# Attention operands placed on chip as two fp32r parts in 64-row tiles, maxima taken over two PSUM banks at once

**Profile.** How to read it: one execution, slowest core, us unless ns; L and a number is a source line. 1 busy time by engine, 2 the same in 40 slices (tenths; PEclk the granted TensorE clock), 3 DMA queues, 4 the chain that set the end, 5 groups by cost and what they waited for, 6 DMA issues and landing times. The chain is left out here.

```text
span 467.5 us, 6562 instructions; the slowest of 8 cores (460.1 to 467.5 us)
## 1 busy us (share of the span) xinstructions
PE 391.1 (84%) x2422; PEld 210.3 (45%) x2422; DVE 280.0 (60%) x596; ACT 226.8 (49%) x447; POOL 81.8 (18%) x91
## 2 busy tenths in 40 slices
PE   4403989999999999999998968867999999994772
PEld 1200113233232423333332256545999999993531
DVE  5812999887888788787850004344544455686335
ACT  1210007667667677676678812415555534652332
POOL 6520000001010030601010131223333324222000
PEclk9955558999999999999999969979999999995755
DMA  6135529200000000000000000000000000000000
GB/s 186 44 120 149 158 74 314 63 1 1 1 2 1 1 2 0 3 0 2 2 1 2 1 0 0 2 1 1 1 1 1 1 0 1 1 0 3 0 0 22
DMA packets 9232, 13.64 MB, mean 29 GB/s; under 512 B 2896, under 2 KB 6832, under 8 KB 8496
## 3 DMA queue, kind: packets, MB, share of 16 engines
q1 hardware_dynamic: 8192, 11.52, 8.0%
q10 hardware_dynamic: 1008, 1.71, 1.2%
HBM read 11.32 MB, written 1.84 MB: 28 GB/s over the span
## 5 line engine op out<-in xcount | busy, mean ns | idle before, releaser
L336 ACT ACTIVATE b_probs<-b_score_ps 128x512 f32<-128x512 f32 x256 | 134.8, 606 | 102.6 <-PE b_score_ps L467 102.6
L377 DVE TENSOR_REDUCE b_half_max<-b_max_ps 128x1 f32<-128x512 f32 x256 | 158.3, 682 | 29.7 <-PE b_max_ps L403 29.7
L403 PE MATMUL b_max_ps<-held_k,held_q 96*128 96x512 bf16 x256 | 107.6, 424 | 28.2 <-DMA held_k<-scratch_parts 23.5
L467 PE MATMUL b_score_ps<-held_q,held_k 98*128 98x512 bf16 x256 | 95.7, 387 | 2.5 <-ACT b_probs L336 2.3
L454 PE MATMUL b_out_ps<-b_probs,held_v 128*9 128x512 f32 x512 | 66.9, 595 | 1.5 <-ACT b_outs L321 0.6
L403 PEld LDWEIGHTS b_max_ps<-held_k,held_q 96*128 96x128 bf16 x256 | 25.4, 99 | 74.9 <-DVE b_half_max L377 36.8
L467 PEld LDWEIGHTS b_score_ps<-held_q,held_k 98*128 98x128 bf16 x256 | 25.1, 101 | 70.9 <-ACT b_probs L336 38.8
L301 POOL TENSOR_TENSOR held_attended<-b_outs,b_inverses 128x512 f32<-128x512 f32 x8 | 10.4, 1299 | 228.4 <-ACT b_inverses L327 228.4
L1008 DVE SCALAR_TENSOR_TENSOR d_state<-d_state,held_keep,d_ps 128x512 f32<-128x512 f32 x14 | 10.5, 748 | 30.6 <-PE d_ps L1085 29.6
L847 ACT ACTIVATE d_qkv<-d_ps 128x256 f32<-128x256 f32 x32 | 11.9, 382 | 29.8 <-DVE d_by_sin L920 29.8
L1027 PE MATMUL d_ps<-held_w_high,held_xt_high 128*128 128x512 f32 x48 | 21.5, 448 | 1.1 <-POOLq L817 1.1
(11 more groups left out here) (164 smaller groups left out, 508.1 us busy)
## 6 DMA issues: line engine op xcount, KB each, us to landing
held_q<-scratch_parts SPq DMA_DIRECT2D x12, 192.0 KB
held_k<-scratch_parts SPq DMA_DIRECT2D x12, 192.0 KB
scratch_parts<-a_parts SPq DMA_DIRECT2D x4, 384.0 KB, 2.6
b_wqkv<-in_wqkv SPq DMA_DIRECT2D x1, 1536.0 KB, 9.5
a_xt<-in_xT SPq DMA_DIRECT2D x2, 256.0 KB, 6.7
a_cos<-in_cos ACTq DMA_DIRECT2D x1, 512.0 KB, 7.8
a_sin<-in_sin ACTq DMA_DIRECT2D x1, 512.0 KB, 8.4
held_w<-in_w SPq DMA_DIRECT2D x2, 256.0 KB, 8.2
```

The source lines that it names most:

```text
L336: nc.scalar.activation(probs[:, n % PROBS], score_ps[:, n % BANKS], ACT.Exp, scale=float(1.0 / np.sqrt(np.float32(HD)))).then_inc(probs_re ...
L377: nc.vector.tensor_reduce(half_max[:, u % 2, hh, qb, keys:keys + 1], max_ps[:, m % BANKS], AX.X, ALU.max).then_inc(max_read, 1)
L403: nc.tensor.matmul(max_ps[:, m % BANKS], q[0:PRODUCT_ROWS, j, hh, first:first + P], k_[0:PRODUCT_ROWS, j, hh, keys * N:(keys + 1) * N], st ...
L467: nc.tensor.matmul(score_ps[:, n % BANKS], k_[0:PRODUCT_ROWS + SHIFTS, j, h, kb * P:(kb + 1) * P], q[0:PRODUCT_ROWS + SHIFTS, j, h, half * ...
```

**Starting point.**

| quantity | value |
|---|---|
| median of 3 runs | 468.98 us (467.63 to 469.06) |
| the profiled execution: time, span of its slowest core | 469.33 us, 467.5 us |
| busy share of the span: TensorE, VectorE, ScalarE, GpSimd | 84%, 60%, 49%, 18% |
| 0 to 24 us (projection and split): TensorE, VectorE busy; granted clock | 10.82, 17.70 us; 0.98 |
| 24 to 43 us (store and load of the parts) | 0.01, 1.08 us; 0.50 |
| 43 to 70.3 us (maxima alone) | 26.00, 25.96 us; 0.50 |
| 70.3 to 239.9 us (scores and maxima) | 165.39, 140.69 us; 0.99 |
| 239.9 to 275 us (scores alone, into the next block) | 29.85, 1.09 us; 0.96 |
| 275 to 468 us (the rest of the network) | 158.99, 93.51 us; 0.86 |

**Reference program.**

```python
q = x @ wq.T + bq;  k = x @ wk.T + bk;  v = x @ wv.T + bv      # split into 16 heads of 8
q = q * cos + rotate_half(q) * sin
k = k * cos + rotate_half(k) * sin
scores = jnp.einsum('bhqd,bhkd->bhqk', q, k) / jnp.sqrt(8.)
attn = jax.nn.softmax(scores, axis=-1)
out = jnp.einsum('bhqk,bhkd->bhqd', attn, v)
```

**Change tried.** The block of projection, its store and the loads are gone; q and k stay on chip. Each is split into two fp32r parts (high by ScalarE, low by GpSimd). 0/1 matrices (`place`), built on chip, place the parts of two heads into 2 x 64 rows by two matmuls; ScalarE moves them from PSUM to q and k, keeping one half of the rows in each move. Maximum and score tiles contract 64 rows, at rows 0 to 63 (heads 0, 1) or 64 to 127 (heads 2, 3), in an order in which a score and the maximum tile beside it lie in different halves. Two maximum tiles lie in neighbouring banks, and one VectorE reduction reads both. PSUM: four banks for maxima (3 before), two for scores (3 before). Three of the sixteen placements run before the first maximum, the other thirteen between the maxima that go ahead of the scores. The diff, cut (the removed block, shown above, and semaphores left out):

```diff
-PARTS = 3
-TWO_ONES = 1.0019378662109375
 SHIFTS = 2
-PRODUCT_ROWS = 96
+TERMS = 4
+ROWS = 2 * TERMS * HD
+PAIRS = HEADS // 2
...
-    BANKS = 3
+    BANKS, MAX_BANKS = 2, 4
     LEAD = STEPS + 12
     TURN_AT = 6
     PROBS = 12
     OUT_AT, FLIP_AT, SPREAD_AT = 1, 2, 4
+    QUERY, KEY = 0, 1
+    SIDES = ((KEY, 0), (KEY, 1), (QUERY, 1), (QUERY, 0))
+    PLACED = [(i, j) for j in range(GROUPS) for i in range(3)] + [(3, j) for j in range(GROUPS)]
+    FIRST = 3
+    BETWEEN = [("place", 3), ("place", 4), ("place", 5), ("value", 0), ("place", 6), ("place", 7), ("place", 8), ("value", 1)]
+    BETWEEN += [("place", t) for t in range(9, len(PLACED))]
+    MOVES = [(t, side) for t in range(len(PLACED)) for side in range(2)]
+    SCORE_HEADS, MAX_HEADS = (0, 1, 2, 3), (2, 0, 3, 1)
...
+        early = sb("b_early", [P, 12, N])
...
+        high, low = sb("a_high", [P, len(SIDES), N], F32R), sb("a_low", [P, len(SIDES), N], F32R)
+        place = sb("a_place", [P, 2, 2, GROUPS * P], F32R)
+        unit_rows, kept_rows = sb("a_unit_rows", [P, 2]), sb("a_kept_rows", [P, 2])
+        q, k_ = sb("b_q", [P, PAIRS, SEQ], F32R), sb("b_k", [P, PAIRS, SEQ], F32R)
...
-        half_max, full_max = sb("b_half_max", [P, 2, GH, UQ, 2]), sb("b_full_max", [P, GH, UQ])
-        shift = sb("b_shift", [P, 2, UQ, SHIFTS, GH], BF16)
-        shift_t = sb("b_shift_t", [SHIFTS * GH, 2, N], BF16)
+        probs = early[:]
+        full_max = sb("b_full_max", [P, 2, GH, UQ])
+        shift = sb("b_shift", [P, 2, UQ, SHIFTS, GH], F32R)
+        shift_t = sb("b_shift_t", [SHIFTS * GH, 2, N])
...
             u, i = divmod(m, STEPS)
-            return u, i // (2 * UQ), i // 2 % UQ, i % 2
+            if u == 0:
+                half, i = divmod(i, STEPS // 2)
+                return u, MAX_HEADS[2 * half + i // 2 % 2], i // 4, i % 2
+            return u, MAX_HEADS[i // 2 % GH], i // 2 // GH, i % 2
+        def rows_of(h):
+            return slice(h // 2 * ROWS, h // 2 * ROWS + ROWS)
+        def pair_of(j, h):
+            return 2 * j + h % 2
...
-                    sp.dma_start(q[PRODUCT_ROWS + s:PRODUCT_ROWS + s + 1, j, :, half * N:(half + 1) * N],
-                                 shift_t[s * GH:(s + 1) * GH, u % 2]).then_inc(shift_loaded[u % 2], 16)
-            for j in range(GROUPS):
-                load(j)
+                    for h in range(2):
+                        sp.dma_start(q[(1 - h) * ROWS // 2 + s::ROWS, pair_of(j, h), half * N:(half + 1) * N].bitcast(F32),
+                                     shift_t[s * GH + h:(s + 1) * GH:2, u % 2]).then_inc(shift_loaded[u % 2], 16)
...
+            def take_low(i):
+                pool.wait_ge(high_ready, i + 1)
+                nc.gpsimd.tensor_tensor(low[:, i], turned[:, i], high[:, i].bitcast(F32), ALU.subtract).then_inc(low_ready, 1)
...
+            by_head = identf[:].rearrange("p (d g) -> p g d", g=HEADS)
+            for z, part, slot in ((KEY, 0, 0), (KEY, 0, 2), (KEY, 1, 1), (KEY, 1, 3), (QUERY, 0, 0), (QUERY, 0, 1), (QUERY, 1, 2), (QUERY, 1, 3)):
+                nc.gpsimd.tensor_copy(place[:, z, part].rearrange("p (g r) -> p g r", r=32)[:, :, slot * HD:(slot + 1) * HD],
+                                      by_head).then_inc(place_ready, 1)
+            for i in range(len(SIDES)):
+                take_low(i)
...
+            def take_high(i):
+                act.wait_ge(turned_ready, i + 1)
+                nc.scalar.activation(high[:, i], turned[:, i], ACT.Copy).then_inc(high_ready, 1)
+            def read_placed(t, side):
+                i, j = PLACED[t]
+                z, k = SIDES[i]
+                act.wait_ge(placed, t + 1)
+                if z == KEY:
+                    nc.scalar.activation(k_[:, pair_of(j, side), k * N:(k + 1) * N], score_ps[:, t % BANKS], ACT.Identity,
+                                         bias=unit_rows[:, 1 - side:2 - side], scale=kept_rows[:, side:side + 1]).then_inc(place_read, 1)
+                else:
+                    nc.scalar.activation(q[:, pair_of(j, side), k * N:(k + 1) * N], score_ps[:, t % BANKS], ACT.Copy,
+                                         scale=kept_rows[:, side:side + 1]).then_inc(place_read, 1)
...
+            take_high(0)
+            take_high(1)
+            act.wait_ge(rows_ready, 2)
+            read_placed(*MOVES[0])
+            take_high(2)
+            read_placed(*MOVES[1])
+            take_high(3)
+            for t, side in MOVES[2:2 * FIRST]:
+                read_placed(t, side)
+            for what, n in BETWEEN:
+                if what == "value":
+                    read_value(n)
+                else:
+                    for side in range(2):
+                        read_placed(n, side)
...
+            for i, (z, k) in enumerate(SIDES):
+                at = slice(k * N, (k + 1) * N)
+                plain, other = (max_ps[:, i % 2 * 2], max_ps[:, i % 2 * 2 + 1])
+                dve.wait_ge(angles_loaded[k], 2 * 16)
+                dve.wait_ge(projected, i + 1)
+                nc.vector.scalar_tensor_tensor(out=cos_part[:, i % 2], in0=plain, scalar=bias[:, 2 * z:2 * z + 1],
+                                               in1=cos[:, at], op0=ALU.add, op1=ALU.mult)
+                nc.vector.scalar_tensor_tensor(out=sin_part[:, i % 2], in0=other, scalar=bias[:, 2 * z + 1:2 * z + 2],
+                                               in1=sin[:, at], op0=ALU.add, op1=ALU.mult).then_inc(angled, 1)
+                dve.wait_ge(angled, i + 1)
+                nc.vector.tensor_tensor(turned[:, i], cos_part[:, i % 2], sin_part[:, i % 2], ALU.add).then_inc(turned_ready, 1)
+                if i == 0:
+                    dve.wait_ge(ident_loaded, 16)
+                    by_side = identf[:].rearrange("p (g s r) -> p s g r", g=2, s=2)
+                    nc.vector.tensor_reduce(unit_rows[:], by_side[:, :, :, 0:SHIFTS], AX.XY, ALU.add).then_inc(rows_ready, 1)
+                    nc.vector.tensor_reduce(kept_rows[:], by_side, AX.XY, ALU.add).then_inc(rows_ready, 1)
...
-                dve.wait_ge(max_done, m + 1)
-                nc.vector.tensor_reduce(half_max[:, u % 2, hh, qb, keys:keys + 1], max_ps[:, m % BANKS], AX.X, ALU.max).then_inc(max_read, 1)
+                if keys == 1:
+                    first = (m - 1) % MAX_BANKS
+                    dve.wait_ge(max_done, m + 1)
+                    nc.vector.tensor_reduce(full_max[:, u % 2, hh, qb:qb + 1], max_ps[:, first:first + 2], AX.XY, ALU.max).then_inc(max_read, 1)
...
+            def place_rows(t):
+                i, j = PLACED[t]
+                z = SIDES[i][0]
+                pe.wait_ge(low_ready, i + 1)
+                if t >= BANKS:
+                    pe.wait_ge(place_read, moved(t - BANKS))
+                for part, source in enumerate((high, low)):
+                    last = nc.tensor.matmul(score_ps[:, t % BANKS], place[:, z, part, j * P:(j + 1) * P], source[:, i],
+                                            start=(part == 0), stop=(part == 1))
+                last.then_inc(placed, 1)
...
+                if m == 0:
+                    pe.wait_ge(place_read, 2 * FIRST - 1)
+                elif m == STEPS // 2:
+                    pe.wait_ge(place_read, 2 * FIRST)
+                elif m % STEPS == 0 and u <= GROUPS:
+                    pe.wait_ge(place_read, moved(FIRST * (u + 1) - 1) if u < GROUPS else len(MOVES))
+                if m >= MAX_BANKS:
+                    pe.wait_ge(max_read, (m - MAX_BANKS) // 2 + 1)
+                else:
+                    pe.wait_ge(angled, len(SIDES))
                 first = half * N + qb * P
-                nc.tensor.matmul(max_ps[:, m % BANKS], q[0:PRODUCT_ROWS, j, hh, first:first + P],
-                                 k_[0:PRODUCT_ROWS, j, hh, keys * N:(keys + 1) * N], start=True, stop=True).then_inc(max_done, 1)
+                nc.tensor.matmul(max_ps[:, m % MAX_BANKS], q[rows_of(hh), pair_of(j, hh), first:first + P],
+                                 k_[rows_of(hh), pair_of(j, hh), keys * N:(keys + 1) * N], start=True, stop=True).then_inc(max_done, 1)
...
+            for i in range(len(SIDES)):
+                project(i)
+            pe.wait_ge(place_ready, 2 * TERMS)
+            for t in range(FIRST):
+                place_rows(t)
+            pe.wait_ge(sums_loaded, 16)
             for m in range(LEAD):
                 beside(m)
+                if m % 2 and m // 2 < len(BETWEEN):
+                    what, n = BETWEEN[m // 2]
+                    (place_rows if what == "place" else project_values)(n)
             for u in range(UNITS):
                 j, half = unit_at(u)
-                pe.wait_ge(shift_loaded[u % 2], (u // 2 + 1) * SHIFTS * 16)
+                pe.wait_ge(shift_loaded[u % 2], (u // 2 + 1) * SHIFTS * 2 * 16)
                 for kb in range(CPB):
-                    for h in range(GH):
-                        n = u * STEPS + kb * GH + h
+                    for at, h in enumerate(SCORE_HEADS):
```

(194 more changed lines are left out.)

13 lines of the change are left out of this document (4 added, 9 removed).

**Forecast.** It took TensorE's wait for parts from HBM (until 42.99 us), then a nearly always busy TensorE (70.3 to 239.9 us), as the bounds; 468.98 - 23.5 + 2.5 + 7 gave about 455.5 us, predicted as 456 us, range 441 to 474.

**After the run.** The edit cost 6.8% of the run time.

The kernel became slower: 499.60 us (496.98 to 501.07) against 468.31 us beside it, 1.068 times (95% interval 1.065 to 1.071). Ratios are of executions that no disturbance of a die lengthened.

A forecast was written before the change was run, and what follows sets the result against it.

The forecast's parts named there:

- First maximum at 19.5 us, 23.5 us gained: Start of the kernel: TensorE's wait for parts from HBM goes, so the first maximum comes at 19.5 us, gaining 23.5 us.
- The maxima ahead of the scores stay bound by VectorE, some 27 us: Between first maximum and first score: the 44 maxima stay bound by VectorE, some 27 us as before the change.
- The sum: Whole kernel: 468.98 - 23.5 + 2.5 + 7, given as about 455.5 us; turning, sums and inverses stay.
- a rival in the stretch of the scores: Scores with maxima: TensorE stays at clock 0.50, a group takes about 4.3 us, kernel about 550 us; slower given 0.18.
- A group of four steps (four scores, four maxima, the product with v) takes 2.88 us: Scores with maxima: four passes vanish but scores wait for banks; group 2.83 to about 2.88 us, 51 groups lose 2.5 us.
- Behind the last maximum 7 us more: Last 13 groups, without maxima: waits for score banks cost about 0.5 us each, 7 us in all.
- The way to a slower kernel: Groups of scores with maxima: clock stays 0.50, some 90 us more, about 550 us; slower given 0.18.

**Why the prediction was wrong.**

The forecast was 456 us, faster; the kernel took 499.6 us, slower. Two things made it so. The larger is that the matmuls that place q and k, and those that project v, now stand between the maxima ahead of the scores, while TensorE runs at half its clock. That stretch went from 27.4 to 50.6 us. With the clock held at 1.00 by filling matmuls (and the one-row bias pass of v left out, worth about 2 us) it took 30.8 us and the kernel 476.5 us. The other is the loss of the third score bank: with three banks back alone, the kernel took 476.7 us. With both, about 461 us, 2.2% faster than before the change (0.8 to 3.6%), in a kernel that leaves out the bias of v.

- **First maximum at 19.5 us, 23.5 us gained.** Right in kind, 3.4 us too much: it came at 22.90 us. The placement of the third side waited for GpSimd's low part until 19.73 us, by itself past the forecast; and ScalarE waits 1.25 us for the rotation of the fourth side and takes its high part (from 20.26 us) ahead of the last moves that the first maximum needs.
- **The maxima ahead of the scores stay bound by VectorE, some 27 us.** This is the step that failed. The sum had no TensorE time for thirteen placements and two projections of v there. By the trace a placement takes 1.15 us and a projection of v 4.0 us at the granted clock of 0.50, together 13 x 1.15 + 2 x 4.0 = 23 us, all in series with the maxima, whose own 1.15 us per pair nearly filled VectorE's 1.22 us. The stretch grew by 23.2 us. The granted clock of 0.50 in this stretch was in the table of the profile before; the forecast used it only for a rival in the stretch of the scores. When the placements moved 32 columns in place of 512, the kernel took 490.3 us and the stretch 42.6 us; ScalarE's moves and VectorE's reductions, unaltered, do not set it. Of the 23.2 us some 18 are the low clock: 19.8 us came back when it was held, less the 2 us of the pass left out.
- **A group of four steps (four scores, four maxima, the product with v) takes 2.88 us.** The mechanism held: score and maximum side by side, and in place of the time won a wait for the exponential two before. The size was off: 3.07 us. The spacings were taken from the bf16 passes of before. An fp32r score at the head of a group or behind a wait runs 0.50 us, not 0.39, so that the third starts 1.18 us after the first (1.07 assumed), and the product with v 2.10 us after it (1.9 assumed). The stretch with maxima became 10.7 us longer, not 2.5. With three banks for scores a group took 2.71 us, and the stretch came back to 0.9 us below its length before.
- **Behind the last maximum 7 us more.** It was 14.8 us. A group is 0.70 us longer (3.07 us against 2.37 us between the starts of two groups before), some 9 us for thirteen; and from 275.8 us on the clock of the slowest core was 0.50 until the products with v ended. A core whose clock came back at 282.5 us took 5.5 us less for this stretch.
- **The way to a slower kernel** was named as the low clock, but in the groups of scores with maxima, where it was 1.00 from about 81 us on. It was low in the stretch before them, as it had been before the change, and again in the last groups without maxima, which then took 4.51 us (4.3 forecast at that clock).
- **The sum.** Its terms, 468.98 - 23.5 + 2.5 + 7, give 455.0 us and not 455.5; nothing hangs on it.

The Trainium skill, "TensorEngine Tiling (Array Packing)", section "PSUM Bottleneck", says that tiling speeds up TensorE but not the emptying of PSUM, which may then be the bottleneck. The trace agrees: ahead of the scores' weight loads TensorE waited 38.8 us for ScalarE before and 102.1 us after. Part of that is the bank taken away, and not the packing: with three score banks it was 65.4 us.

**What to carry to other kernels.**

Work put "beside" a stage must be priced on the engine that will run it, at the clock granted in that stage: here the same instructions took 33.0 us on a core that kept its clock and 52.8 us on one that lost it. Before a bank is moved from one buffer to another, walk through one period of the in-order engine with the new number of buffers: with two score banks the wait for one cost more than packing the array saved, and even with three the scores with maxima took 166.5 us where they had taken 167.4. A loss that is the sum of two causes should be undone one at a time and then together, since either alone left the kernel slower than before.

**What the hardware showed that was not expected.**

- **A busy TensorE did not get its clock back.** After the change the engine's records are busy for 12.00 of 12 us from 24 to 36 us and again from 36 to 48 us, at a granted clock of 0.50 (1.2 of 2.4 GHz); it rose at 81.3 us, behind the first product with v. The clock had fallen at 19.8 us, when TensorE's weight loads had waited 1.2 us and 2.3 us for GpSimd. With those waits filled, and a matmul behind each pair of maxima that had no placement beside it, the same maxima and placements ran at 1.00 on two cores of eight, and on all eight once the pass over one row that adds the bias of v was left out too. The Trainium skill, "TensorE: Matmul & The Clock Gate", section "What's actually happening", says that the throttled state is the default and that activity releases it; the fall behind those waits agrees, the 24 us at 0.50 with a busy engine do not.
- **The fall near a one-row pass.** With the waits filled, the clock fell on six of eight cores, 1 to 3 us after the start of the fp32 matmul over one row; without that pass it stayed at 1.00 up to the first score on all eight. That the pass is the cause is not shown: with three score banks besides, and no such pass either, the clock fell on five of eight cores at 51 to 56 us, 3 to 6 us ahead of the first score.
- **Halves of the array.** Two 64-row passes in different halves start within 0.01 us. The Trainium skill, "TensorE: Matmul & The Clock Gate", section "The mechanism", says that tiles in different row groups overlap, and the trace agrees. Two maxima in the same half with the change to the full array behind them took 0.66 us at 1.00 and 1.15 us at 0.50; what of it is the change was not measured apart.
- **One reduction over two banks saved nothing:** it took 1.22 us, and before two over one bank started 0.60 us apart.
